# Host-side layouts for a four-layer conditional kernel, and its last layer with stationary weights in fp32r passes

### Which function is being tuned?

```python
# layer 0: gated MLP, 2 of 8 experts per block plus one shared expert (inner width 512)
w, sel = top_k(softmax(cond), 2); w = w / w.sum(-1)
mlp = lambda x, g, u, d: (gelu(x @ g) * (x @ u)) @ d
x = x + sum_e dense_w[:, e] * mlp(x, skill_gate[e], skill_up[e], skill_down[e]) + mlp(x, shared_gate, shared_up, shared_down)
# layer 1: one expert per block, argmax(cond), hidden width 256
e = argmax(cond)
x = x + (silu(x @ W_up[e].T + b_up[e]) * (x @ W_gate[e].T + b_gate[e])) @ W_down[e].T + b_down[e]
# layer 2: one 128x128 weight per block, the cond-weighted sum of eight masked ones
x = x + einsum('bnt,bot->bno', x, einsum('bg,got->bot', cond, weight * mask)) + bias
# layer 3: a base product and a low-rank one, 8 groups of rank 16, weighted by cond
h = einsum('btc,erc->bter', x, As)
x = x + x @ W_base.T + b_base + 2.0 * einsum('bter,eor,be->bto', h, Bs, cond)
```

### Which lines change?

- Host: x comes feature-major (128 x 4096), the output is returned feature-major, and the weights of all layers come packed and turned as the kernel keeps them. The transposes of x and of the weights on TensorE, and ScalarE's copies of them out of PSUM, are gone; loads go straight into place.
- Shared expert: TensorE's third down pass of a unit (the one on the low part of the hidden values) is issued after the unit's up products instead of before them. GpSimd's split of the hidden values also waits for the down products of two units before.
- Start: the load of `cond` moves from GpSimd's to the SyncE queue, ScalarE's exponential ahead of the rounding of x, and the rounding of the shared gate weights to VectorE; the warming matmuls are eight in a row.
- Layer 3: base and outer low-rank products have stationary weights and 512 moving columns, in three fp32r passes each; so has the inner low-rank product on all tiles, where it was plain fp32 on the last two. ScalarE rounds x and the weighted low-rank values and adds the output bias; VectorE makes the low parts. The outer low-rank product runs one step later than before. The last tile is done in halves of 256 columns, its outer low-rank product in fp32, each half stored by itself.

```diff
...
-        l3_t = sb("l3_t", [P, 3, P])
-        a_hi, a_lo = sb("a_hi", [P, P], F32R), sb("a_lo", [P, P], F32R)
-        bias_t = sb("bias_t", [P, NBIAS])
-        bias3 = sb("bias3", [P, D])
+        l3_all = sb("l3_all", [P, 3 * P + 2])
+        l3_t = l3_all[:, 0:3 * P].rearrange("p (n c) -> p n c", n=3)
+        l2_bias, base_bias = l3_all[:, 3 * P:3 * P + 1], l3_all[:, 3 * P + 1:]
+        l3_hi, l3_lo = sb("l3_hi", [P, 3, P], F32R), sb("l3_lo", [P, 3, P], F32R)
...
+                cols = slice(t * BANK, (t + 1) * BANK)
+                sp.dma_start(xT[:, cols], x_dram[:, cols]).then_inc(x_loaded[t], 16)
+            sp.dma_start(logits[:], cond).then_inc(cond_loaded, 16)
             load_x(0)
             sp.dma_start(raw_shared[:, I:GU], sh_up).then_inc(up_loaded, 16)
-            sp.dma_start(raw_shared_dn.rearrange("p (c h) -> p c h", c=C0),
-                         sh_down.rearrange("(c p) h -> p c h", p=P)).then_inc(down_loaded, 16)
+            sp.dma_start(raw_shared_dn, sh_dn).then_inc(down_loaded, 16)
             for t in range(1, SH_T):
                 load_x(t)
-            sp.dma_start(skill_gu[:, :, 0:I], sk_gate.rearrange("e h i -> h e i")).then_inc(skills_loaded, 16)
-            sp.dma_start(raw_l2, l2_weight.rearrange("g o t -> o g t")).then_inc(l2_loaded, 16)
-            sp.dma_start(raw_mask, l2_mask).then_inc(l2_loaded, 16)
-            sp.dma_start(raw_up, w_up.rearrange("e (c p) d -> p (e c) d", p=P)).then_inc(l1_loaded, 16)
-            sp.dma_start(raw_gate[:], w_gate.rearrange("e (c p) d -> p (e c) d", p=P)).then_inc(l1_loaded, 16)
...
-            sp.dma_start(skill_gu[:, :, I:GU], sk_up.rearrange("e h i -> h e i")).then_inc(skills_loaded, 16)
-            sp.dma_start(skill_dn, sk_down.rearrange("e (c p) h -> p (e c) h", p=P)).then_inc(skills_loaded, 16)
-            sp.wait_ge(turned, SH_H)
-            sp.dma_start(raw_down, w_down.rearrange("e d h -> d e h")).then_inc(l1_loaded, 16)
+            sp.dma_start(raw_l2_mask, l2_dram).then_inc(l2_loaded, 16)
+            sp.dma_start(skill_gu[:], sk_gu).then_inc(skills_loaded, 16)
+            sp.dma_start(skill_dn, sk_dn).then_inc(skills_loaded, 16)
+            sp.dma_start(l3_all[:], l3_dram).then_inc(small_loaded, 16)
+            sp.dma_start(l1_w[:], l1_dram).then_inc(l1_loaded, 16)
             rows = PARTS * E
             sp.wait_ge(masked_split, 1)
...
-            for m in range(SH_T):
+            for m in range(SH_T - 1):
+                cols = slice(m * BANK, (m + 1) * BANK)
                 sp.wait_ge(out_ready, m + 1)
-                sp.dma_start(out_rows[m * BANK:(m + 1) * BANK].rearrange("(g p) d -> p g d", p=P),
-                             out_tok[:, GR * m:GR * (m + 1), :]).then_inc(out_stored, 16)
-            sp.wait_ge(out_stored, 16 * SH_T)
+                sp.dma_start(out[:, cols], out_t[:, cols]).then_inc(out_stored, 16)
+            sp.wait_ge(out_ready_dve, 1)
+            sp.dma_start(out[:, TOK - HALF:], out_t[:, TOK - HALF:]).then_inc(out_stored, 16)
+            sp.wait_ge(out_stored, 16 * (SH_T + 1))
...
-            def split_hidden(s, j):
+            def split_hidden(s, j, first=False):
                 pool.wait_ge(hid_rounded, s + 1)
+                if not first:
+                    pool.wait_ge(dn_done, 2 * s - 2)
                 nc.gpsimd.tensor_tensor(hid_lo[:, j, :], wide_hid[:, j, :], hid_hi[:, j, :].bitcast(F32),
                                         ALU.subtract).then_inc(hid_split, 1)
...
-                act.wait_ge(turned, t + 1)
-                nc.scalar.activation(x_hi[:, j, :], ps[:, M_BANK + j, :], ACT.Copy).then_inc(x_rounded, 1)
-            def move_x(t, j):
-                act.wait_ge(x_split, t + 1)
-                nc.scalar.activation(xT[:, bass.ds(t * BANK, BANK)], ps[:, M_BANK + j, :], ACT.Copy).then_inc(moved_act, 1)
-            act.wait_ge(gate_loaded, 16)
-            nc.scalar.activation(shared_hi[:, 0:I], raw_shared[:, 0:I], ACT.Copy).then_inc(gate_rounded, 1)
+                act.wait_ge(x_loaded[t], 16)
+                nc.scalar.activation(x_hi[:, j, :], xT[:, bass.ds(t * BANK, BANK)], ACT.Copy).then_inc(x_rounded, 1)
+            act.wait_ge(gap_ready, 1)
+            nc.scalar.activation(expd, diff, ACT.Exp).then_inc(gap_exp, 1)
             round_x(0, 0)
             act.wait_ge(up_loaded, 16)
             nc.scalar.activation(shared_hi[:, I:GU], raw_shared[:, I:GU], ACT.Copy).then_inc(up_rounded, 1)
-            act.wait_ge(gap_ready, 1)
             act.wait_ge(ident_made, 1)
-            nc.scalar.activation(expd, diff, ACT.Exp).then_inc(gap_exp, 1)
             nc.scalar.activation(table_scratch[:], ident[:, 0:1], ACT.Gelu_apprx_tanh)
...
-            def move_w(n):
-                act.wait_ge(turned, SH_T + n + 1)
-                bank = ps[:, M_BANK + n % 2, :]
-                if n == 0:
-                    nc.scalar.activation(l3_t[:].rearrange("p n c -> p (n c)"), bank[:, 0:3 * P], ACT.Copy)
-                    nc.scalar.activation(bias_t[:], bank[:, 3 * P:3 * P + NBIAS], ACT.Copy).then_inc(moved_act, 1)
...
-                elif n < 1 + E:
-                    nc.scalar.activation(l1_w[:, n - 1, 0:2 * H1], bank, ACT.Copy).then_inc(moved_act, 1)
-                else:
-                    e = 2 * (n - 1 - E)
-                    nc.scalar.activation(l1_w[:, e:e + 2, L1_DN:L1_B], bank.rearrange("p (e c) -> p e c", e=2),
-                                         ACT.Copy).then_inc(moved_act, 1)
...
-            for m in range(SH_T):
+            def move_x3(m):
                 act.wait_ge(l2_done, m + 1)
                 if m >= 2:
                     act.wait_ge(x3_turned, m - 1)
                 nc.scalar.activation(x3_tok[:, m % 2, :], ps[:, m % 2, :], ACT.Copy).then_inc(x3_moved, 1)
+            def round_x3(m):
                 act.wait_ge(x3_turned, m + 1)
                 if m >= 2:
+                    act.wait_ge(base_done, m - 1)
+                nc.scalar.activation(x3_hi[:, m % 2, :], ps[:, 2 + m % 2, :], ACT.Identity,
+                                     bias=l2_bias).then_inc(x3_rounded, 1)
+            def round_lora(m):
+                act.wait_ge(lora_ready, m + 1)
+                if m >= 2:
                     act.wait_ge(l3_done, m - 1)
-                nc.scalar.activation(x3[:, m % 2, :], ps[:, 2 + m % 2, :], ACT.Identity,
-                                     bias=bias_t[:, NBIAS - 1:NBIAS]).then_inc(x3_ready, 1)
-                if m < SH_T - 2:
-                    act.wait_ge(x3_ready, m + 1)
-                    nc.scalar.activation(x3_hi[:, m % 2, :], x3[:, m % 2, :], ACT.Copy).then_inc(x3_rounded, 1)
-                if X2_EARLY + m < len(X2_ACT):
-                    g = X2_ACT[X2_EARLY + m]
+                nc.scalar.activation(lora_hi[:, m % 2, :], lora_h[:, m % 2, :], ACT.Copy).then_inc(lora_rounded, 1)
+            def add_bias(m):
+                act.wait_ge(l3_done, m + 1)
+                y = ps[:, 6 + m % 2, :] if m < SH_T - 1 else LAST_Y[0]
+                n = BANK if m < SH_T - 1 else HALF
+                nc.scalar.activation(out_t[:, m * BANK:m * BANK + n], y, ACT.Identity,
+                                     bias=base_bias).then_inc(out_ready, 1)
+            act.wait_ge(small_loaded, 16)
+            move_x3(0)
+            for s in range(SH_T + 2):
+                if s >= 3:
+                    add_bias(s - 3)
+                if s + 1 < SH_T:
+                    move_x3(s + 1)
+                if s < SH_T:
+                    round_x3(s)
+                if 1 <= s < SH_T:
+                    round_lora(s - 1)
+                if s < SH_T and X2_EARLY + s < len(X2_ACT):
+                    g = X2_ACT[X2_EARLY + s]
                     order(g, block_cols(act, g * BT))
+            add_bias(SH_T - 1)
+            act.wait_ge(out_ready, SH_T)
+            act.dma_start(out[:, TOK - BANK:TOK - HALF],
+                          out_t[:, TOK - BANK:TOK - HALF]).then_inc(out_stored, 16)
...
-                V.tensor_tensor(x_lo[:, j, :], ps[:, M_BANK + j, :], x_hi[:, j, :].bitcast(F32),
+                V.tensor_tensor(x_lo[:, j, :], xT[:, bass.ds(t * BANK, BANK)], x_hi[:, j, :].bitcast(F32),
                                 ALU.subtract).then_inc(x_split, 1)
...
+            dve.wait_ge(gate_loaded, 16)
+            V.tensor_copy(shared_hi[:, gate], raw_shared[:, gate]).then_inc(gate_rounded, 1)
...
-            V.tensor_copy(a_hi[:], l3_t[:, 1, :]).then_inc(a_rounded, 1)
-            dve.wait_ge(a_rounded, 1)
-            V.tensor_tensor(a_lo[:], l3_t[:, 1, :], a_hi[:].bitcast(F32), ALU.subtract).then_inc(a_split, 1)
+            dve.wait_ge(wbot_free, 2)
+            V.tensor_copy(l3_hi[:], l3_t).then_inc(l3_rounded, 1)
+            dve.wait_ge(l3_rounded, 1)
+            V.tensor_tensor(l3_lo[:], l3_t, l3_hi[:].bitcast(F32), ALU.subtract).then_inc(l3_split, 1)
...
+            def split_x3(m):
+                dve.wait_ge(x3_rounded, m + 1)
```

(211 more changed lines are left out.)

110 lines of the change are left out of this document (23 added, 87 removed).

### Where does the old version spend its time?

One profiled execution on the slowest core, in us unless ns is written; L12 is line 12 of the kernel. 1 busy time (PEld: TensorE's weight loads), 2 busy tenths in 40 slices (PEclk: granted clock), 3 DMA queues, 4 the chain that ended last, 5 costly groups with the idle time before them and its releaser, 6 DMA issues.

```text
span 368.9 us, 10680 instructions
## 1 busy us (share of the span) xinstructions
PE 350.9 (95%) x2646; PEld 317.5 (86%) x2646; DVE 286.2 (78%) x824; ACT 232.0 (63%) x545; POOL 201.8 (55%) x567
## 2 busy tenths in 40 slices
PE   4999789999999999999999999999979999999996
PEld 3667558778999999999999999999969999997884
DVE  3899997776668888888888888888837989883443
ACT  3533123346776777777777777776667888855540
POOL 6445355667514777777777777774355550017600
PEclk9999999999999999999999999999989999999999
DMA  8999900003000000000000000002820000000223
GB/s 228 347 281 302 273 5 2 0 3 75 17 0 3 2 0 0 2 0 0 0 0 0 0 0 0 0 0 51 163 46 3 0 0 0 0 0 22 68 59 87
DMA packets 20614, 18.78 MB, mean 51 GB/s; under 512 B 4862, under 2 KB 16167, under 8 KB 20519
## 3 DMA queue, kind: packets, MB, share of 16 engines
q1 hardware_dynamic: 20416, 18.24, 18.2%
q10 hardware_dynamic: 144, 0.26, 0.3%
q0 software_dynamic: 32, 0.00, 0.0%
HBM read 15.59 MB, written 2.92 MB: 50 GB/s over the span
## 4 chain that ended last, share of the span: by engine, by line
PE 74%; issue 15%; POOL 8%; POOLq 1%; DVE 1%; ACT 0%; DVEq 0%
PE ps L1383 15%; PE ps L1330 9%; PE ps L1373 8%; PE ps L1374 8%; PE ps L1375 8%; POOL hid_lo L441 5%; PE ps L1337 4%; PE ps L1353 3%; PE ps L1424 2%; PE ps L1523 2%; PE ps L1520 2%; PE ps L1480 2%; PE ps L1364 2%; POOL late L516 1%; PE ps L1239 1%
## 5 line engine op out<-in xcount | busy, mean ns | idle before, releaser
L1383 PE MATMUL ps<-hid_buf,slot_down 128*128 128x256 f32 x256 | 75.8, 379 | 0.0
L994 DVE TENSOR_TENSOR hid_buf<-ps,act_buf 128x256 f32<-128x256 f32 x142 | 56.3, 413 | 25.1 <-ACT act_buf L638 23.6
L441 POOL TENSOR_TENSOR hid_lo<-hid_buf,hid_hi 128x512 fp32r<-128x512 f32 x32 | 45.3, 1414 | 38.6 <-DVE hid_hi L914 38.6
L638 ACT ACTIVATE act_buf<-ps 128x256 f32<-128x256 f32 x142 | 50.6, 377 | 13.5 <-PE ps L1375 7.7
L1373 PE MATMUL ps<-x_hi,slot_hi 128*128 128x256 f32 x128 | 47.5, 371 | 0.4 <-DVE slot_lo L988 0.4
L1373 PE MATMUL ps<-x_hi,shared_hi 128*128 128x256 f32 x128 | 47.8, 374 | 0.0
L1330 PE MATMUL ps<-late,slots 128*128 (+1 forms) x304 | 42.9, 286 | 3.0 <-POOL late L516 2.7
L1016 DVE SCALAR_TENSOR_TENSOR x<-ps,w_skill,x 128x32 f32 x256 | 45.4, 235 | 0.4 <-PE ps L1383 0.4
L458 POOL COPY slot_x<-arena 128x32 f32 x196 | 45.2, 277 | 0.0
L468 POOL TENSOR_TENSOR x_lo<-slot_x,x_hi 128x256 fp32r<-128x256 f32 x32 | 23.8, 745 | 37.4 <-ACT x_hi L611 37.4
L572 ACT ACTIVATE act_buf<-ps 128x512 f32<-128x512 f32 x32 | 19.1, 597 | 35.5 <-PE ps L1249 34.9
(11 more groups left out here) (222 smaller groups left out, 906.7 us busy)
## 6 DMA issues: line engine op xcount, KB each, us to landing
skill_gu<-masked_weight SPq DMA_DIRECT2D x3, 768.0 KB
arena<-in_x_dram SPq DMA_DIRECT2D x8, 256.0 KB, 5.5
skill_gu<-n_L_cond_skill_gate_dram SPq DMA_DIRECT2D x1, 2048.0 KB, 9.9
skill_gu<-in_L_cond_skill_up_dram SPq DMA_DIRECT2D x1, 2048.0 KB, 11.4
out_dram<-l_w SPq DMA_DIRECT2D x8, 256.0 KB, 2.3
arena<-in_L_cond_W_down_dram SPq DMA_DIRECT2D x1, 1024.0 KB, 16.4
masked_weight<-arena SPq DMA_DIRECT2D x1, 768.0 KB, 5.0
arena<-in_L_cond_weight_dram SPq DMA_DIRECT2D x1, 512.0 KB, 10.6
```

The lines of the kernel that those rows point to most:

```text
L441: nc.gpsimd.tensor_tensor(hid_lo[:, j, :], wide_hid[:, j, :], hid_hi[:, j, :].bitcast(F32), ALU.subtract).then_inc(hid_split, 1)
L638: nc.scalar.activation(act_buf[:, q, :], ps[:, G_BANK + q, 0:UNIT], ACT.Gelu_apprx_tanh).then_inc(act_done, 1)
L994: V.tensor_tensor(hid_buf[:, q, :], ps[:, G_BANK + q, UNIT:2 * UNIT], act_buf[:, q, :], ALU.mult).then_inc(hid_ready, 1)
L1383: T.matmul(ps[:, Y_BANK + 1 - j, 0:KC], slot_dn[j][:, bass.ts(c, D)], hid_buf[:, c, :], start=c == 0, stop=c == C0 - 1).then_inc(dn_done, 1)
```

### What were the times without the change?

| | |
|---|---|
| median of 3 runs | 369.97 us (368.05 to 371.24) |
| the profiled execution's own time | 370.71 us |
| its span in the profile | 368.9 us |
| TensorE matmul busy | 350.9 us (95%) |
| TensorE weight load busy | 317.5 us (86%) |
| VectorE busy | 286.2 us (78%) |
| ScalarE busy | 232.0 us (63%) |
| GpSimd busy | 201.8 us (55%) |
| chain that ended last | PE 74%, issue 15%, POOL 8%, DVE 1% |
| granted clock, mean | 0.995 |

### What happened to the run time?

Run time went down by 4.1%.

The changed kernel takes 354.91 us (354.67 to 355.37, 4 runs) against 370.43 us (368.05 to 371.24) before; the ratio is 0.9593, with a 95% interval from 0.9546 to 0.9639, so it is faster by 4.1%. The profiled execution has a span of 353.2 us, where the one before had 368.9.

The account below looks back on a forecast made before the run. TensorE was taken to bound the kernel almost everywhere, unless VectorE takes its place. The terms 4.8 + 2.2 + 2.5 + 2.3 + 1.2 = 13 us took 370 to 357 us, 8 in 10 between 352 and 363.5.

Parts of the forecast that it names:

- Weight transposes: Last shared tile and first expert tiles: 52 transposes of 5.7 us leave TensorE, the fuller engine there; 4.8 us counted.
- Transposes of x: Between 0 and 60 us: 3.5 us of transposes leave TensorE, but VectorE is as full; 2.2 us counted.
- The third down pass behind the up products: Shared expert: TensorE's 3.7 us wait for GpSimd's low part goes, with VectorE nearly full; 2.5 us counted.
- The three terms of the shared expert and the half tiles: Weight transposes, transposes of x and the third down pass, counted at 4.8, 2.2 and 2.5 us.
- Layer 3: Last stage: three passes replace four fp32 matmuls per product, 0.69 us for 0.89; 2.3 us counted of 3.3.
- fear of ScalarE: In layer 3 ScalarE gets two more wide passes a tile besides block copies, so 2.3 us of 3.3 counted.
- Start and end: No transpose between first load and first product; shorter addition and store for the last half tile; 1.2 us together.

### Why was the prediction right, and where it was not?

The prediction was 357 us, between 352 and 363.5, for 354.9 us measured: TensorE bounds the kernel, and what leaves its path leaves the time, unless VectorE takes its place. This mechanism holds. **The main cause of the gain is work that left TensorE's path: transposes worth 6.6 us and layer 3 worth 3.7 us, of 15.5.** With 76 of the 84 transposes (24 of 32 of x and all 52 of weights) put back as bare TensorE work, without any copy or wait of theirs, the stages of the shared expert and the half tiles grew by 5.4 and 1.2 us. With layer 3 put back as it was, the last stage grew from 33.7 to 37.4 us, which is its length before the change. The rest is the earlier start and the moved third pass. Undone one at a time, the transposes cost 6.6 us and layer 3 3.7 us by their stages, and with the load of `cond` or the third pass put back the kernel took 4.8 and 4.2 us more. That is more than 15.5 us together, because the transposes and the third pass overlap, and because the load put back late now holds up one step more than before the change.

Term by term. The placing of the blocks, in the middle of the shared expert at about 50 us, is the cut between the stretch that VectorE sets and the one that TensorE sets.

- **Weight transposes**, counted 4.8 us of 5.7. About right: of the 6.6 us measured for all, some 1.3 belong to 12 transposes of x in the same stretch (12 x 0.11 us), and 5.3 are left. Sixteen of them stand in the half tiles and cost 1.2 us of 1.8; what took up the rest was not looked into.
- **Transposes of x**, counted 2.2 us of 3.5. Too much, and for a reason that the step had seen but not followed to its end: VectorE was as full as TensorE in the first part. Up to the placing of the blocks the stretch is 38.8 us before, 38.7 after, and 38.7 with the transposes put back. There they cost nothing at all, not a share. With 12 roundings taken from VectorE to ScalarE the same stretch fell to 35.7 us with TensorE's work unchanged, so VectorE sets it. Only the 12 transposes behind the placing count; the step placed all of x ahead of 60 us, while the last ones ran at 73 us.
- **The third down pass behind the up products**, counted 2.5 us. It cannot be priced by itself. The trace before showed a wait of 3.7 us there, 3.2 of it in the stretch that VectorE sets. Between the kernel before and the changed one with its transposes put back, the move (with ScalarE's copies gone) was worth 0.9 us behind the placing, 41.6 to 40.7 us. With the transposes gone and the move undone the wait grew to 6.3 us, the same stretch from 35.3 to 38.5 us, and the kernel took 359.1 us, 4.2 more. The three terms of the shared expert and the half tiles came to 9.5 us in the sum and to 7.3 us in the stages (0.1 + 6.3 + 0.9).
- **Layer 3**, counted 2.3 us of 3.3 for fear of ScalarE. The fear was wrong: ScalarE is busy for 21.6 of 33.7 us there and TensorE's products follow each other without a gap, the two of a tile at 0.70 us where they took 0.89. The 0.5 us that the step gave the inner product of the last two tiles was too much: each took 0.86 us before and 0.69 in three passes, 0.3 us together. With the end, counted together with the start, the stage gave 3.7 us.
- **Start and end**, counted 1.2 us together. The step failed in its size and in its cause. It looked at the transpose between the first load and the first product, and not at the numbers of the router. Before the change these landed so late on GpSimd's queue that VectorE began its selection at 5.9 us, ahead of the low part of the gate weights that TensorE needed, and TensorE waited 1.5 us in its first product. On the SyncE queue the selection begins at 3.3 us. The first hidden values came at 10.3 us instead of 12.2 us in one profile of the old program and 13.4 in another, in which the first products started 0.43 us apart and not 0.23. So the start gave 1.9 or 3.1 us. With only this load and the exponential behind it put back, the first hidden values came at 14.3 us and the kernel took 359.7 us, 4.8 more: worse than the start before the change, because the change also made VectorE round the gate weights, behind the same selection. VectorE sets the next 39 us, and those 4.0 us at the start went through to the end. From its issue at 0.86 us to VectorE's first step the load took 2.4 us on the SyncE queue, against 4.5 us, from 1.38 to 5.88, on GpSimd's. The Trainium skill, page "DMA: Bandwidth & Descriptors", section "Latency and other measured facts", states some 0.6 us to the first byte for a transfer by the hardware path and 1 us for one by GpSimd. The traces agree in the direction, but they show the time to the use of the data, and the difference there is 2.1 us.
- **Layer 1**, not in the sum. It is 2.7 us shorter between the two profiles, and this is no effect that the change was shown to have. TensorE waits there, and four other profiles name the load of the layer 2 weights as what it waits for: 2.7 us in the profile before, after which the granted clock was 0.5 (1.2 GHz) for 3.4 us; 1.4 us in the one after, and the clock stayed at 1.0 (2.4 GHz). With matmuls put ahead of this wait in the old kernel the stage took 65.4 us, not 67.5, but the median stayed, 369.66 against 369.46 us, as most of its executions had no such fall.

So the sum of 13 us, for 15.7 us between the profiles, has errors on both sides: 2.2 us too much in the shared expert and the half tiles, 2.1 too little in layer 3, the start and the end, 0.1 in the full tiles, and the 2.7 us of layer 1. Against the other profile of the old program, with the slower start and no fall in layer 1, the gain is 15.0 us: 2.1 too much, 3.4 too little, and 0.7 in the other stages. That the forecast came within 2.1 us owes something to luck, since the errors partly cancel. That second profile also accounts for the medians, which differ by 14.6 to 15.5 us though most executions of the old program have no fall. Whether most of them have the slower start is not shown; ten executions of the old program with the added matmuls fall into two groups, 368.4 to 368.7 us and 369.5 to 370.0 us, which would fit. What stays open: this, how often the load in layer 1 comes late with each program, and why the third pass ahead of the up products also cost 1.0 us in the stretch that VectorE sets.

### What carries over to other kernels?

Cut the trace at the same pieces of work before and after, and ask of each stretch which engine sets its length: work taken from the other engine there is worth nothing, and not a share. A wait that the trace shows is the price of that wait with the work that now stands ahead of it; if the same change takes that work away, the wait grows, so two such terms must be priced together. And look at the small load that a serial chain begins with: `cond`, 4 KB, used 2.6 us later, with the exponential behind it, cost 4.0 us by the stages and 4.8 us by the medians, more than the whole of layer 3 gave, because the engine that waits for it is the one that sets the pace.

### What did the runs show of the hardware?

- **The first products can run at half rate with a recorded clock of 1.00.** In the changed kernel the first passes of 512 columns start 0.43 us apart, from 6.6 to 10.4 us, though eight warming matmuls had kept TensorE busy from 1.6 to 5.4 us; later passes start 0.23 us apart. It varies between executions: the same start with the transposes put back had 0.23 us from 7.1 us on, and of two profiles of the old program one had 0.23 us from 10.2 us on and the other 0.43 us up to 13.1. The Trainium skill, page "TensorE: Matmul & The Clock Gate", section "Wait — 56ns, not 53.3ns?", gives 426.7 ns between starts for 512 columns at 1.2 GHz and 215.7 ns at 2.4 GHz: the traces agree at the slower level with 0.43 us, and their 0.23 us is a little longer than the figure for the faster one. So the distance between starts shows a slow clock where the window's clock column did not. With the router's load put back the column did show it, 0.50 over the same passes.
- **Whether a wait was followed by a slow clock varied.** After idle times of 2.7 us and of 2.0 us in layer 1 the clock was at 0.5 for 3.4 us; after 1.9, 1.8, 1.7, 1.6 and 1.4 us in other kernels it stayed at 1.0. Where it fell, the layer 1 stage took 66.9 and 67.5 us, elsewhere 64.8 to 65.4.
- **A small step of VectorE is not always small.** The same operation on 128 x 8 numbers took 0.29 us in the changed kernel and 1.17 us with the router's load put back, where it ran beside GpSimd's subtraction of 512 columns and ended 0.03 us after it, at 7.72 and 7.69 us. In the kernel before, the last step of the selection, on 128 x 1 numbers, took 1.06 us beside the same subtraction and ended 0.01 us after it; in the changed kernel, ahead of the subtraction, it took 0.16 us. That GpSimd's work is the cause was not tried. Another small step, begun in the kernel before while the subtraction ran, took 0.16 us as usual.
